# Rotary matmuls two steps behind their projection, a ring of four product buffers, and input, residual and output moved in pieces: one transformer layer on eight cores

## The chip, the cores and the metric

The kernel runs on the 8 cores of one Trainium2 chip. The 16 batch rows are split two per core, and the cores exchange nothing. The metric is the device time in microseconds (us) of the slowest core.

## What is computed

A layer norm of x feeds two branches, causal attention with rotary embedding (16 heads of 64) and a gated channel mix, and both are added to x:

```python
xn = _layernorm(x, axis=-1)
K, Q, V = jnp.split(xn @ W_kqv.T, 3, axis=-1)     # each to (b, h, L, d), h=16, d=64
Q, K = _rope(Q, pos, THETA), _rope(K, pos, THETA)
scores = where(causal, einsum('bhqd,bhkd->bhqk', Q, K) / sqrt(d), min)
attn = einsum('bhqk,bhkd->bhqd', softmax(scores), V)  ->  @ W_o.T
x_prev = xn shifted by one token
xr, xk = mu_r * xn + (1 - mu_r) * x_prev, mu_k * xn + (1 - mu_k) * x_prev
ffn = sigmoid(xr @ W_r) * (square(relu(xk @ W_k)) @ W_v)
out = x + attn + ffn          # x: (16, 2048, 1024), float32
```

## The kernel before

Each core works through 8 **blocks** (2 sequences of 4 blocks of 512 tokens, `b` = 0 to 7, J = `b % 4`). Channels lie on the 128 partitions in 8 chunks, tokens on the free axis. Every block has 64 **steps**. In a step TensorE (PE) makes the scores of one unit (a head and 128 query rows against all earlier keys, so 1 chunk of 512 keys at J = 0 and 4 at J = 3), a part of the probability times V product of an older set of units (`pv`), and one **filler**: 8 matmuls of 128x512 of a projection (16 of 256 columns for V). `fillers()` is the table that says which filler stands at which step. Of block b it runs K and V 4 to 7 at steps 0 to 7, the output projection O of block b-1 at 10 to 13 and 19 to 22, Q 4 to 7 at 14 to 18, the gate projections r and k, the sums `s` (step 27) and `q` (step 35) for the layer norm of block b+1, K 0 to 3 of block b+1 at 40 to 43, its V and Q at 46 to 56, and the second channel-mix product v up to step 60. A prologue of some 20 steps prepares block 0; eight O fillers close the last block.

Each engine has a loop over the same steps, written out by hand, and they meet by semaphores. In a step VectorE (DVE) takes the row maximum of the scores (L797, or L802 and L807 at J = 3), then takes the filler's result out of PSUM (`take`). ScalarE (ACT) computes the exponential (`soft`, L877 and L881) and takes the fillers r, k and V. SyncE (SP) issues, in order, the DMA transposes of the probabilities (`pt<-pbuf`, L407), weight loads and stores and the rotary maps. GpSimd (POOL) widens the reciprocals (L467), squares and gates, and issues the DMAs that cast or accumulate: first-use weight loads (L444), the input x (L451), the residual add of x onto `f2` (L483) and the output store (L489).

**Rotary.** For a K or Q filler of step g, VectorE multiplies the result by the sine and the cosine map into a pair of buffers in `rt` (L748, L749; L752, L753 for Q), two pairs in turn. At step g+1 PE adds the two products by an identity and a swap matrix into the filler's own PSUM bank (`rope`, L605, L606), and ACT copies the sum to `ktil` or `q` (L915). Only then may the bank be written again (`a_rope`).

**Banks.** Scores have six PSUM banks, `pv` one. Fillers take banks 4, 5 and 7 in turn in the prologue, at J = 0 and J = 1; at J = 2 and J = 3 the scores need 4 and 5, and every filler uses bank 7. At J = 3 the filler is cut in two: its first half stands ahead of the second pair of score chunks, its second half behind.

**Bulk transfers.** x of block b+1 (2 MB in float32, cast to bf16) is loaded by one DMA after the last Q filler (step 19). `s` waits for all of it. The residual add (2 MB read) is two DMAs after the last v filler (step 61). The output of block b-1 (2 MB) is one DMA after its last O filler (step 23).

Of the kernel before, what the change touches and what calls it, by code (L numbers as in the profile page):

```python
# [18 lines left out]
CH = C // 128  # L19
# [206 lines left out]

def last_on_bank(bank, i):

    for k in range(i - 1, -1, -1):
        if BANK[k] == bank:  # L230
            return k
    return -1

# [13 lines left out]
def build_program():  # L247
# [67 lines left out]
    f33 = f3[:].rearrange("p (c t) -> p c t", c=CH)  # L315
    by_sin = [rt[:][:, 1024 * i:1024 * i + 512] for i in range(2)]
    by_cos = [rt[:][:, 1024 * i + 512:1024 * i + 1024] for i in range(2)]
    rtw = rt[:].bitcast(F32)
# [18 lines left out]
    d_r = [sem(f"d_r{i}") for i in range(2)]  # L337
    d_mu, d_x, d_map, d_y, d_res = (sem("d_" + n) for n in ("mu", "x", "map", "y", "res"))

# [37 lines left out]
    def sync(e):  # L377
# [41 lines left out]
        for g in range(FIRST, LAST):  # L419
# [11 lines left out]
            for S in range(len(SETS)):  # L431
                if rec_step(S) + 1 == g:
                    r_turn(S)
        e.wait_ge(d_y, 16 * NBLK)


    def gpsimd(e):
# [7 lines left out]

        def x_load(b):
            if b > 0:
                e.wait_ge(p_fl, filled("Q", b - 1, 7))
                e.wait_ge(v_xt, b)
                e.wait_ge(d_x, 16 * b)  # L450
            e.dma_start(out=xn3[:, :, 1:513], in_=x_h[b // NJ, b % NJ].rearrange("p (c t) -> p c t", c=CH)  # L451
                        ).then_inc(d_x, 16)

        def x_sq(b, c):
            e.wait_ge(d_x, 16 * (b + 1))
            if b > 1:
                e.wait_ge(d_y, 16 * (b - 1))
            e.tensor_tensor(out=f23[b % 2][:, c, :], in0=xn3[:, c, 1:513], in1=xn3[:, c, 1:513], op=OP.mult  # L458
                            ).then_inc(g_sq, 1)
# [19 lines left out]

        def residual(b):  # L480
            e.wait_ge(v_fl, evac("v", b, 7))
            for half in range(2):
                e.dma_start(out=f2[b % 2][:][:, 2048 * half:2048 * half + 2048],  # L483
                            in_=x_h[b // NJ, b % NJ][:, 2048 * half:2048 * half + 2048],
                            accum_op=OP.add).then_inc(d_res, 16)
# [5 lines left out]
        x_load(0)  # L491
        for g in range(FIRST, LAST):
# [30 lines left out]
            for b in range(NBLK):  # L523
                for c in range(CH):
                    if sq_step(b, c) == g:
                        x_sq(b, c)
                if b < LASTB and step_of("Q", b, 7) + 1 == g:
                    x_load(b + 1)
                if step_of("v", b, 7) + 1 == g:
                    residual(b)  # L530
                if step_of("O", b, 7) + 1 == g:
                    y_store(b)
        e.wait_ge(d_y, 16 * NBLK)


    def tensor(e):
        def wait_bank(i):

            k = last_on_bank(BANK[i], i)
            if k >= 0 and FILL[k][1] in "KQ":  # L540
                e.wait_ge(a_rope, rope_count(k))
            elif k >= 0:
                e.wait_ge(a_fl if by_act(FILL[k][1]) else v_fl, evac_count(k))
            if BANK[i] < 6 and FILL[i][0] >= 64 * NBLK:
                e.wait_ge(a_exp, parts_before(NBLK))
            elif BANK[i] < 6 and FILL[i][0] >= 64 * NJ:
                e.wait_ge(a_exp, parts_before(NJ) - 2)

        def filler(i, half):
            st, kind, b, n = FILL[i]  # L550
            out = bank(BANK[i])
            if half == 0:
                wait_bank(i)
                if kind == "s":
                    e.wait_ge(d_x, 16 * (b + 1))
# [44 lines left out]
        def rope(i):  # L600
            R = rope_count(i)
            e.wait_ge(v_fl, evac_count(i))
            if R == 1:
                e.wait_ge(g_init, 9)
            e.matmul(bank(BANK[i]), ident[:], by_cos[R % 2], start=True, stop=False)  # L605
            e.matmul(bank(BANK[i]), swap[:], by_sin[R % 2], start=False, stop=True).then_inc(p_rope, 1)  # L606

# [17 lines left out]
        def score_wait(b, u, part):  # L625
# [6 lines left out]
            elif b:  # L632
                early = (1, 1, 0, 0)[k] if J == 0 else (2, 0)[k] if J == 1 else 0 if J == 2 else (1, 0, 0)[k]
                e.wait_ge(a_exp, pb - early)
                if J == 2 and k == 1:
                    end = max(i for i, f in enumerate(FILL) if f[0] < 64 * b)
                    for bk in (4, 5):
                        i = last_on_bank(bk, end + 1)
                        if FILL[i][1] in "KQ":
                            e.wait_ge(a_rope, rope_count(i))  # L640
                        e.wait_ge(a_fl if by_act(FILL[i][1]) else v_fl, evac_count(i))

# [25 lines left out]
        for g in range(FIRST, LAST):  # L668
# [3 lines left out]
            if live:  # L672
# [18 lines left out]
            if live and J == 3:  # L691
                score_wait(b, u, 1)
                scores(b, u, (2, 3), 2 * ((2 * u + 1) % 3))
            if g in AT:
                filler(AT[g], 1)


    def vector(e):
# [25 lines left out]
        def take(i):  # L724
# [5 lines left out]
            if kind in "KQ":  # L730
                if n % 4 == 0:
                    e.wait_ge(d_map, 16 * (b + 1))
                if rope_count(i) > 2:
                    e.wait_ge(p_rope, rope_count(i) - 2)
            if kind == "O" and n == 0:
                e.wait_ge(d_res, 32 * (b + 1))
            e.wait_ge(p_fl, i + 1)
# [8 lines left out]
            elif kind == "K":  # L746
                R = rope_count(i) % 2
                e.tensor_tensor(out=by_sin[R], in0=src, in1=smap, op=OP.mult)  # L748
                e.tensor_tensor(out=by_cos[R], in0=src, in1=cmap, op=OP.mult).then_inc(v_fl, 1)  # L749
            elif kind == "Q":  # L750
                R = rope_count(i) % 2
                e.scalar_tensor_tensor(out=by_sin[R], in0=src, scalar=0.125, in1=smap, op0=OP.mult, op1=OP.mult)  # L752
# [112 lines left out]
    def scalar(e):  # L865
# [144 lines left out]
```

## Time and profile before

| what | us |
|---|---|
| median of 3 runs | 2107.33 |
| lowest and highest of them | 2064.03, 2130.61 |
| the profiled execution | 2046.41 |
| its span, first to last instruction, slowest core (0) | 2044.8 |
| spans of the other seven cores | 1996.7 to 2042.5 |
| blocks 0 to 3 in the trace of core 0, by the first row maximum of each | 82.4, 259.9, 474.8, 731.4 (end 1063.6) |
| blocks 4 to 7 | 1063.6, 1243.7, 1458.5, 1715.9 (end 2044.8) |

Durations below come from the one profiled execution, which was some 3% quicker than the median of the three runs. A wait is written as the engine with the buffer and line that was late, an arrow, and what ended the wait. PE's time is at two clock levels: a granted clock of 1.00 is 2.4 GHz, 0.50 is 1.2 GHz, and a value between is the mix in a stretch.

### The profile page before, as it was taken

How to read it: one execution, taken by the hardware profiler on the slowest of the kernel's cores; microseconds unless marked ns; L12 is line 12 of the kernel's file. 1: busy time of each engine (PE TensorE's matmuls, PEld its weight loads, DVE VectorE, ACT ScalarE, POOL GpSimd, SP SyncE). 2: the span in 40 equal slices, each digit the busy share in tenths (PEclk: the TensorE clock that was granted, in tenths of full speed). 3: DMA queues.
4: the chain of work that ended last, by engine and by line, in shares of the span. 5: the costliest groups of instructions: out<-in, count | busy, mean ns of one | idle time of the engine just before them, and what ended most of it. 6: DMA issues, size and time to landing. Idle time of an engine off the chain costs nothing.

```text
span 2044.8 us, 31967 instructions; the slowest of 8 cores (1996.7 to 2044.8 us)
## 1 busy us (share of the span) xinstructions
PE 1581.3 (77%) x8832; PEld 683.1 (33%) x8832; DVE 1208.2 (59%) x1746; ACT 865.6 (42%) x1632; POOL 291.4 (14%) x362
## 2 busy tenths in 40 slices
PE   3667877886888868787768987888788887877784
PEld 1323432342333423232324333334243342323332
DVE  3436565656566667476565646565664766765662
ACT  0233343443445436354433433444343543545651
POOL 3115011400031000030000400040001300001100
PEclk8998999897899979888879998999798997988877
DMA  8799899866898878876784747897779886778885
GB/s 142 114 158 189 170 149 209 173 151 119 165 224 159 155 133 173 188 155 139 149 149 114 202 123 111 156 213 155 135 154 217 169 156 135 155 162 178 156 149 113
DMA packets 684810, 323.02 MB, mean 158 GB/s; under 512 B 613968, under 2 KB 650848, under 8 KB 683616
## 3 DMA queue, kind: packets, MB, share of 16 engines
q1 hardware_dynamic: 643712, 272.72, 65.9%
q0 software_dynamic: 40928, 48.25, 15.3%
q8 instruction: 80, 1.31, 0.3%
q14 instruction: 90, 0.74, 0.1%
HBM read 169.88 MB, written 31.46 MB: 98 GB/s over the span
## 4 chain that ended last, share of the span: by engine, by line
PE 49%; DVE 12%; DMA 11%; issue 11%; SPq 8%; ACT 6%; POOL 2%; DVEq 0%; ACTq 0%; POOLq 0%
PE ps L595 26%; PE ps L616 7%; DMA pt<-pbuf 7%; SPq L407 6%; PE ps L583 6%; PE ps L662 4%; PE ps L605 2%; DMA xn<-x 2%; DVE nm L797 2%; DVE rt L749 1%; DVE rt L753 1%; POOL f L458 1%; DVE xn L717 1%; PE ps L606 1%; ACT pbuf L883 1%
## 5 line engine op out<-in xcount | busy, mean ns | idle before, releaser
L877 ACT ACTIVATE pbuf<-ps,nm 128x128 bf16<-128x128 f32 (+11 forms) x384 | 365.2, 952 | 327.6 <-DVE nm L797 252.5
L797 DVE TENSOR_REDUCE nm<-ps 128x1 f32<-128x128 f32 (+11 forms) x384 | 388.4, 1016 | 170.4 <-PE ps L621 168.3
L616 PE MATMUL ps<-ktil,q 64*128 64x512 bf16 (+3 forms) x1280 | 367.5, 374 | 106.9 <-ACT pbuf L877 64.2
L595 PE MATMUL ps<-f,wbuf 128*128 128x512 bf16 x1536 | 396.1, 398 | 26.4 <-ACT tmp L902 9.4
L595 PE MATMUL ps<-xn,wbuf 128*128 128x512 bf16 x1024 | 303.4, 443 | 72.8 <-ACT ktil L915 33.2
L807 DVE TENSOR_SCALAR_CACHE_REDUCE ps<-ps,nm 128x640 f32<-128x640 f32 (+3 forms) x128 | 139.8, 1093 | 180.7 <-PE ps L621 177.3
L467 POOL CAST rb<-rec 128x256 bf16<-128x256 f32 (+1 forms) x96 | 49.4, 514 | 1316.4 <-DVE rec L823 1316.4
L881 ACT ACTIVATE pbuf<-ps,nm 128x1024 bf16<-128x1024 f32 x128 | 142.5, 1113 | 220.8 <-DVE ps L807 207.1
L662 PE MATMUL ps<-pt,vtok 128*64 128x256 bf16 (+2 forms) x2048 | 180.3, 309 | 70.1 <-DMA pt<-pbuf 60.8
L616 PEld LDWEIGHTS ps<-ktil,q 64*128 64x128 bf16 x1280 | 83.0, 96 | 390.9 <-issue 377.1
L595 PEld LDWEIGHTS ps<-f,wbuf 128*128 128x128 bf16 x1536 | 135.5, 100 | 211.6 <-issue 81.5
L595 PEld LDWEIGHTS ps<-xn,wbuf 128*128 128x128 bf16 x1024 | 102.4, 108 | 236.7 <-issue 163.0
L802 DVE TENSOR_REDUCE nm<-ps 128x1 f32<-128x1024 f32 x128 | 156.0, 1219 | 10.5 <-PE ps L616 10.2
L662 PEld LDWEIGHTS ps<-pt,vtok 128*64 128x64 bf16 x2048 | 106.8, 119 | 119.9 <-issue 105.7
L595 PE MATMUL ps<-attn,wbuf 128*128 128x512 bf16 x512 | 127.1, 389 | 21.5 <-DVE f L758 11.5
L605 PE MATMUL ps<-rt,ident 128*128 128x512 bf16 x128 | 51.2, 400 | 112.1 <-DVE rt L749 57.7
L583 PE MATMUL ps<-wbuf,xn 128*128 128x256 bf16 x1024 | 125.4, 274 | 7.6 <-ACT ktil L915 4.4
L883 ACT ACTIVATE pbuf<-ps,nm 128x640 bf16<-128x640 f32 (+3 forms) x128 | 121.3, 947 | 0.0
L620 PE MATMUL ps<-mtile,sel 64*128 64x128 bf16 x512 | 114.4, 225 | 0.0
L748 DVE TENSOR_TENSOR rt<-ps,mapblk 128x512 bf16<-128x512 f32 x64 | 44.2, 691 | 115.6 <-PE ps L595 115.6
L915 ACT ACTIVATE ktil<-ps 128x512 bf16<-128x512 f32 x64 | 38.1, 596 | 162.8 <-PE ps L606 162.8
L583 PEld LDWEIGHTS ps<-wbuf,xn 128*128 128x128 bf16 x1024 | 95.0, 98 | 31.6 <-issue 17.4
(69 smaller groups left out, 1493.9 us busy)
## 6 DMA issues: line engine op xcount, KB each, us to landing
wbuf<-wtmp SPq DMA_DIRECT2D x196, 512.0 KB, 4.2
y<-f POOLq DMA_DIRECT2D x8, 2048.0 KB, 10.2
wtmp<-wbuf SPq DMA_DIRECT2D x28, 512.0 KB, 6.4
xn<-x POOLq DMA_DIRECT2D x8, 1024.0 KB, 12.2
pt<-pbuf SPq DMA_TRANSPOSE x512, 4.1
f<-x POOLq DMA_DIRECT2D x16, 512.0 KB, 11.9
wbuf<-wkqvt POOLq DMA_DIRECT2D x12, 512.0 KB, 10.2
mapblk<-ropemaps SPq DMA_DIRECT2D x8, 512.0 KB, 7.7
```

The costliest lines, as they stand in the source:

```text
L407: e.dma_start_transpose(out=pt_set(b, s)[:, j, 0:kext // 128, 128 * tl:128 * tl + 128], in_=p_slot(b, u)[:, 0:kext]).then_inc(d_p[U % 6], 16)
L583: mm = e.matmul(out[:, 256 * half:256 * half + 256], xn3[:, ci, 1 + 128 * tt:129 + 128 * tt], wb[:, ci, :], start=(ci == 0), stop=(ci == C ...
L595: mm = e.matmul(out, wb[:, ci, 128 * fc2:128 * fc2 + 128], rhs, start=(ci == 0), stop=(ci == CH - 1))
L616: mm = e.matmul(ps[:, co:co + N], qs, kt3[r:r + 64, h // 2, 512 * chn:512 * chn + N], start=True, stop=not D)
L620: e.matmul(ps[:, c:c + 128], sel[r:r + 64, 64:192], mtile[r:r + 64, 64:192], start=False, stop=False)
L662: mm = e.matmul(ps[64 * j:64 * j + 64, 512 * 6 + qs:512 * 6 + qh], vt3[:, kti, 64 * (h0 + j):64 * (h0 + j) + 64], pt_set(b, s)[:, j, kti, ...
L797: e.tensor_reduce(out=nm[:, u:u + 1], in_=ps[:, co:co + kext], axis=AX.X, op=OP.max, negate=True).then_inc(v_max, 1)
L802: e.tensor_reduce(out=nm0[:, u:u + 1], in_=ps[:, c0:c0 + 1024], axis=AX.X, op=OP.max, negate=True).then_inc(v_max, 1)
L807: e.tensor_scalar(out=ps[:, c1:c1 + k1], in0=ps[:, c1:c1 + k1], scalar1=-1.0, scalar2=nm0[:, u:u + 1], op0=OP.mult, op1=OP.min, accum_out= ...
L877: e.activation(P[:, 0:kext], ps[:, co:co + kext], AF.Exp, bias=nm[:, u:u + 1], scale=1.0, accum_out=l0[:, u:u + 1]).then_inc(a_exp, 1)
L881: e.activation(P[:, 0:1024], ps[:, c0:c0 + 1024], AF.Exp, bias=nm[:, u:u + 1], scale=1.0, accum_out=l0[:, u:u + 1]).then_inc(a_exp, 1)
L883: e.activation(P[:, 1024:kext], ps[:, c1:c1 + k1], AF.Exp, bias=nm[:, u:u + 1], scale=-1.0, accum_out=l1[:, u:u + 1]).then_inc(a_exp, 1)
```

## The change

Four edits.

1. `rope` moves from one step after its filler to two (`rope_step(i)`), on PE and on ACT, and stands ahead of `pv` instead of behind it. The ring of product pairs in `rt` grows from two to four. The wait for a bank now follows the last use of it, filler or rotary sum (`use_before`), so a rotary sum in a one-bank block also waits for the later filler's result to be taken out.
2. At J = 3, in a step with a rotary sum, both halves of the filler stand behind the second pair of score chunks.
3. x is loaded in 4 pieces at steps 19, 21, 23 and 25, the residual is added in 8 pieces at steps 47, 49, 52, 54, 60, 62, 64 and 66, the output is stored in 4 pieces, each a step after its second O filler (12, 14, 21, 23). Each piece has its own semaphore. `s` waits for all four pieces of x, the squares and the O fillers' results for their own.
4. The end of the program waits for the four output semaphores.

```diff
+def rope_step(i):
+    return FILL[i][0] + 2
...
+def use_before(bank, g, is_filler):
+    for st, what, i in reversed(USES):
+        if (st, what) < (g, is_filler) and BANK[i] == bank:
+            return what, i
+    return None
...
+def x_step(b, p):
+    return FIRST if b == 0 else step_of("Q", b - 1, 7) + 1 + 2 * p
...
+def res_step(b, n):
+    return (64 * b + 47 + 2 * n + (n > 1)) if n < 4 else 64 * b + 60 + 2 * (n - 4)
...
-    by_sin = [rt[:][:, 1024 * i:1024 * i + 512] for i in range(2)]
+    by_sin = [rt[:][:, 1024 * i:1024 * i + 512] for i in range(4)]
...
-            e.dma_start(out=xn3[:, :, 1:513], in_=x_h[b // NJ, b % NJ].rearrange("p (c t) -> p c t", c=CH)
-                        ).then_inc(d_x, 16)
+            e.dma_start(out=xn3[:, 2 * p:2 * p + 2, 1:513],
+                        in_=x_h[b // NJ, b % NJ].rearrange("p (c t) -> p c t", c=CH)[:, 2 * p:2 * p + 2, :]
+                        ).then_inc(d_x[p], 16)
...
-        def residual(b):
-            e.wait_ge(v_fl, evac("v", b, 7))
-            for half in range(2):
-                e.dma_start(out=f2[b % 2][:][:, 2048 * half:2048 * half + 2048],
+        def residual(b, n):
+            e.wait_ge(v_fl, evac("v", b, n))
+            e.dma_start(out=f2[b % 2][:][:, 512 * n:512 * n + 512],
...
-        def y_store(b):
-            e.wait_ge(v_fl, evac("O", b, 7))
-            e.dma_start(out=y_h[b // NJ, b % NJ], in_=f2[b % 2][:]).then_inc(d_y, 16)
+        def y_store(b, p):
+            e.wait_ge(v_fl, evac("O", b, 2 * p + 1))
+            e.dma_start(out=y_h[b // NJ, b % NJ][:, 1024 * p:1024 * p + 1024],
+                        in_=f2[b % 2][:][:, 1024 * p:1024 * p + 1024]).then_inc(d_y[p], 16)
...
         def rope(i):
             R = rope_count(i)
             e.wait_ge(v_fl, evac_count(i))
+            wait_use(BANK[i], rope_step(i), 0)
...
+            if g in ROPE_AT:
+                rope(ROPE_AT[g])
             for S in range(len(SETS)):
                 if PVS[S] <= g < PVS[S] + DUR[SETS[S][0] % NJ]:
                     pv(S, g - PVS[S])
-            if g - 1 in AT and FILL[AT[g - 1]][1] in "KQ":
-                rope(AT[g - 1])
-            if g in AT:
+            late = g in ROPE_AT and live and J == 3
+            if g in AT and not late:
                 filler(AT[g], 0)
             if live and J == 3:
                 score_wait(b, u, 1)
                 scores(b, u, (2, 3), 2 * ((2 * u + 1) % 3))
+            if g in AT and late:
+                filler(AT[g], 0)
...
-                if rope_count(i) > 2:
-                    e.wait_ge(p_rope, rope_count(i) - 2)
-            if kind == "O" and n == 0:
-                e.wait_ge(d_res, 32 * (b + 1))
+                if rope_count(i) > 4:
+                    e.wait_ge(p_rope, rope_count(i) - 4)
+            if kind == "O":
+                e.wait_ge(d_res[n], 16 * (b + 1))
...
-            if g in AT and FILL[AT[g]][1] in "KQ":
-                rope_out(AT[g])
+            if g + 1 in ROPE_AT:
+                rope_out(ROPE_AT[g + 1])
```

**Order on PE, block 0, steps 1 and 2.** `ktil,q` rows are scores, `mtile,sel` the causal mask, `xn,wbuf` a K filler, `rt` the rotary sum. Before:

```order
L616 MATMUL ps<-ktil,q 128x128
L620 MATMUL ps<-mtile,sel 128x128
L621 MATMUL ps<-mtile,sel 128x64
L605 MATMUL ps<-rt,ident 128x512
L606 MATMUL ps<-rt,swap 128x512
L595 MATMUL ps<-xn,wbuf 128x512 x8
L616 MATMUL ps<-ktil,q 128x256
L620 MATMUL ps<-mtile,sel 128x128
L621 MATMUL ps<-mtile,sel 128x64
L605 MATMUL ps<-rt,ident 128x512
L606 MATMUL ps<-rt,swap 128x512
L595 MATMUL ps<-xn,wbuf 128x512 x8
```

After, the same place:

```order
L650 MATMUL ps<-ktil,q 128x128
L654 MATMUL ps<-mtile,sel 128x128
L655 MATMUL ps<-mtile,sel 128x64
L628 MATMUL ps<-xn,wbuf 128x512 x8
L650 MATMUL ps<-ktil,q 128x256
L654 MATMUL ps<-mtile,sel 128x128
L655 MATMUL ps<-mtile,sel 128x64
L639 MATMUL ps<-rt,ident 128x512
L640 MATMUL ps<-rt,swap 128x512
L628 MATMUL ps<-xn,wbuf 128x512 x8
L650 MATMUL ps<-ktil,q 128x256
L654 MATMUL ps<-mtile,sel 128x128
```

The rotary sum of step 0's filler has left step 1, and the first one stands in step 2, so a whole filler lies between it and the filler it belongs to.

**Order on PE at J = 3, the first rotary sum of block 3.** Before:

```order
L605 MATMUL ps<-rt,ident 128x512
L606 MATMUL ps<-rt,swap 128x512
L595 MATMUL ps<-xn,wbuf 128x512 x4
L616 MATMUL ps<-ktil,q 128x512
L616 MATMUL ps<-ktil,q 128x128
L620 MATMUL ps<-mtile,sel 128x128
L621 MATMUL ps<-mtile,sel 128x64
L595 MATMUL ps<-xn,wbuf 128x512 x4
```

After (one step later, unit 2):

```order
L639 MATMUL ps<-rt,ident 128x512
L640 MATMUL ps<-rt,swap 128x512
L650 MATMUL ps<-ktil,q 128x512
L650 MATMUL ps<-ktil,q 128x256
L654 MATMUL ps<-mtile,sel 128x128
L655 MATMUL ps<-mtile,sel 128x64
L628 MATMUL ps<-xn,wbuf 128x512 x8
```

The filler, in two halves around the scores before, is one row of 8 behind them.

**Order on POOL, block 1, around steps 12 to 26.** `xn<-x` is the input of block 2, `y<-f` the output of block 0, `f<-tmp` a gate, `rb<-rec` the widening. Before:

```order
L467 CAST rb<-rec 128x512
L451 DMA xn<-x 128x8x512
L489 DMA y<-f 128x4096
L475 TENSOR_SCALAR f<-tmp 128x512
L467 CAST rb<-rec 128x512
L475 TENSOR_SCALAR f<-tmp 128x512 x3
L458 TENSOR_TENSOR f<-xn 128x512 x2
```

After:

```order
L510 DMA y<-f 128x1024 x2
L489 CAST rb<-rec 128x512
L472 DMA xn<-x 128x2x512
L510 DMA y<-f 128x1024
L472 DMA xn<-x 128x2x512
L510 DMA y<-f 128x1024
L472 DMA xn<-x 128x2x512
L497 TENSOR_SCALAR f<-tmp 128x512
L489 CAST rb<-rec 128x512
L497 TENSOR_SCALAR f<-tmp 128x512
L472 DMA xn<-x 128x2x512
L497 TENSOR_SCALAR f<-tmp 128x512 x2
```

One load and one store have become four and four, set between the gates and the widening.

## Rows read from the trace of the kernel before

**Rows 1.** Busy time by stretch: blocks 0, 1, 3, after a burst, between bursts

```profile
core 0: us, PE busy (x) PEld busy (x) DVE busy (x) ACT busy (x) POOL busy (x), PEclk, DMA share, GB/s
82.40:259.90 177.50, 132.53 (x739) 59.52 (x740) 93.81 (x164) 61.99 (x172) 42.60 (x47) 0.91 0.97 163
259.90:474.80 214.90, 168.23 (x934) 73.88 (x934) 129.91 (x175) 90.07 (x172) 36.01 (x40) 0.94 0.93 169
...
731.40:1063.60 332.20, 254.99 (x1418) 101.63 (x1417) 211.19 (x334) 162.20 (x301) 33.10 (x44) 0.86 0.78 154
724.00:744.00 20.00, 11.49 (x48) 4.04 (x49) 13.25 (x17) 6.34 (x11) 2.07 (x3) 0.67 1.01 158
300.00:320.00 20.00, 17.41 (x95) 6.87 (x93) 13.09 (x18) 8.24 (x16) 0.91 (x1) 1.00 1.27 219
```

**Rows 2.** Waits over the whole span: us in total, times, longest

```profile
PE ps L662 <- DMA pt<-pbuf: 60.8, 16, 13.4
...
PE ps L595 <- ACT ktil L915: 36.4, 24, 5.3
...
PE ps L595 <- ACT q L915: 24.9, 24, 1.3
```

**Rows 3.** Waits of PE in blocks 0 and 1

```profile
PE ps L605 <- DVE rt L749: 19.2, 15, 4.5
...
PE ps L605 <- DVE rt L753: 16.1, 16, 1.4
```

**Rows 4.** Waits of PE in blocks 4 and 5

```profile
PE ps L605 <- DVE rt L749: 17.0, 14, 5.2
PE ps L605 <- DVE rt L753: 15.8, 16, 1.2
```

**Rows 5.** Waits of PE before block 0

```profile
PE ps L572 <- DMA xn<-x: 16.1, 1, 16.1
...
PE ps L605 <- DVE rt L749: 6.3, 4, 1.6
PE ps L605 <- DVE rt L753: 6.2, 4, 1.5
```

**Rows 6.** Timeline at the residual add and start of block 5: start us, us

```profile
1237.37 1.82 POOL L483 DMA_DIRECT2D f<-x  x2 [6.07 <-DVE f L756]
...
1238.90 21.90 SPq L407 DMA_TRANSPOSE pt<-pbuf  x5
...
1240.87 3.59 PE L595 MATMUL ps<-xn,wbuf 128*128 128x512 bf16 x8
...
1246.50 1.91 PE L595 MATMUL ps<-xn,wbuf 128*128 128x512 bf16 x8
...
1258.17 0.80 PE L616 MATMUL ps<-ktil,q 64*128 64x512 bf16 x2 [9.77 <-ACT pbuf L877]
```

**Rows 7.** Waits of PE after the first residual add

```profile
PE ps L616 <- ACT pbuf L877: 7.0, 2, 4.8
```

**Rows 8.** Waits of PE after the seventh residual add

```profile
PE ps L616 <- ACT pbuf L877: 4.3, 2, 2.4
PE ps L595 <- ACT ktil L915: 3.1, 1, 3.1
```

**Rows 9.** Waits of PE after the first output store

```profile
PE ps L662 <- DMA pt<-pbuf: 13.4, 1, 13.4
```

**Rows 10.** Timeline at the second input load

```profile
135.81 0.88 POOL L451 DMA_DIRECT2D xn<-x  x1
...
158.71 3.57 PE L572 MATMUL ps<-xn,ones 128*128 128x512 bf16 x8 [17.40 <-DMA xn<-x]
158.99 0.93 POOL L444 DMA_DIRECT2D wbuf<-wkt  x1 [21.65 <-DMA wtmp<-wbuf]
```

**Rows 11.** Timeline of the end

```profile
2017.67 3.12 PE L662 MATMUL ps<-pt,vtok 128*64 128x256 bf16 x32 [13.39 <-DMA pt<-pbuf]
```

**Rows 12.** The output store: issue ns, landing

```profile
DMA to landing us min/median/max: 6.5/10.2/20.5
```

More of the change, by code:

```diff
@@ L224, in rope_count @@
     return ROPES.index(i) + 1
[L227 to L232, printed above, removed]
+def rope_step(i):
+    return FILL[i][0] + 2
+ROPE_AT = {rope_step(i): i for i in ROPES}
+USES = sorted([(FILL[i][0], 1, i) for i in range(len(FILL))] + [(rope_step(i), 0, i) for i in ROPES])
+def use_before(bank, g, is_filler):
[7 more added lines that the diff above has]
+    return (64 * b + 47 + 2 * n + (n > 1)) if n < 4 else 64 * b + 60 + 2 * (n - 4)
 def sq_step(b, c):
@@ L315, in build_program @@
     f33 = f3[:].rearrange("p (c t) -> p c t", c=CH)
-    by_sin = [rt[:][:, 1024 * i:1024 * i + 512] for i in range(2)]
-    by_cos = [rt[:][:, 1024 * i + 512:1024 * i + 1024] for i in range(2)]
+    by_sin = [rt[:][:, 1024 * i:1024 * i + 512] for i in range(4)]
+    by_cos = [rt[:][:, 1024 * i + 512:1024 * i + 1024] for i in range(4)]
     rtw = rt[:].bitcast(F32)
@@ L337, in build_program @@
     d_r = [sem(f"d_r{i}") for i in range(2)]
-    d_mu, d_x, d_map, d_y, d_res = (sem("d_" + n) for n in ("mu", "x", "map", "y", "res"))
+    d_x = [sem(f"d_x{i}") for i in range(4)]
+    d_y = [sem(f"d_y{i}") for i in range(4)]
+    d_res = [sem(f"d_res{i}") for i in range(CH)]
+    d_mu, d_map = sem("d_mu"), sem("d_map")
     p_fl, p_qk, p_pv, p_rope = sem("p_fl"), sem("p_qk"), sem("p_pv"), sem("p_rope")
@@ L433, in sync @@
                     r_turn(S)
-        e.wait_ge(d_y, 16 * NBLK)
+        for p in range(4):
+            e.wait_ge(d_y[p], 16 * NBLK)
     def gpsimd(e):
@@ L444, in load_cast, with x_load @@
             e.dma_start(out=wb3[w % NSLOT], in_=src).then_inc(d_wc[w % NSLOT], 16)
-        def x_load(b):
+        def x_load(b, p):
             if b > 0:
@@ L478, in gate @@
                 e.tensor_tensor(out=f13[:, n, :], in0=f13[:, n, :], in1=f13[:, n, :], op=OP.mult).then_inc(g_f, 1)
-        def residual(b):
-            e.wait_ge(v_fl, evac("v", b, 7))
-            for half in range(2):
-                e.dma_start(out=f2[b % 2][:][:, 2048 * half:2048 * half + 2048],
-                            in_=x_h[b // NJ, b % NJ][:, 2048 * half:2048 * half + 2048],
-                            accum_op=OP.add).then_inc(d_res, 16)
-        def y_store(b):
-            e.wait_ge(v_fl, evac("O", b, 7))
-            e.dma_start(out=y_h[b // NJ, b % NJ], in_=f2[b % 2][:]).then_inc(d_y, 16)
-        x_load(0)
+        def residual(b, n):
+            e.wait_ge(v_fl, evac("v", b, n))
+            e.dma_start(out=f2[b % 2][:][:, 512 * n:512 * n + 512],
+                        in_=x_h[b // NJ, b % NJ][:, 512 * n:512 * n + 512],
+                        accum_op=OP.add).then_inc(d_res[n], 16)
+        def y_store(b, p):
+            e.wait_ge(v_fl, evac("O", b, 2 * p + 1))
+            e.dma_start(out=y_h[b // NJ, b % NJ][:, 1024 * p:1024 * p + 1024],
+                        in_=f2[b % 2][:][:, 1024 * p:1024 * p + 1024]).then_inc(d_y[p], 16)
+        for p in range(4):
+            x_load(0, p)
         for g in range(FIRST, LAST):
@@ L526, in gpsimd, with wait_use @@
                         x_sq(b, c)
[L527 to L533, printed above, removed]
-    def tensor(e):
-        def wait_bank(i):
[L539 to L543, printed above, removed]
+                for p in range(4):
+                    if b > 0 and x_step(b, p) == g:
+                        x_load(b, p)
+                    if step_of("O", b, 2 * p + 1) + 1 == g:
+                        y_store(b, p)
+                for n in range(CH):
+                    if res_step(b, n) == g:
+                        residual(b, n)
+        for p in range(4):
+            e.wait_ge(d_y[p], 16 * NBLK)
+    def tensor(e):
+        def wait_use(bk, g, is_filler):
+            use = use_before(bk, g, is_filler)
+            if use is None:
+                return
+            what, k = use
+            if what == 0:
+                e.wait_ge(a_rope, rope_count(k))
+            else:
+                e.wait_ge(a_fl if by_act(FILL[k][1]) else v_fl, evac_count(k))
+        def wait_bank(i):
+            wait_use(BANK[i], FILL[i][0], 1)
             if BANK[i] < 6 and FILL[i][0] >= 64 * NBLK:
@@ L554, in filler @@
                 if kind == "s":
-                    e.wait_ge(d_x, 16 * (b + 1))
+                    for p in range(4):
+                        e.wait_ge(d_x[p], 16 * (b + 1))
                     if b == 0:
@@ L602, in rope @@
             e.wait_ge(v_fl, evac_count(i))
+            wait_use(BANK[i], rope_step(i), 0)
             if R == 1:
                 e.wait_ge(g_init, 9)
-            e.matmul(bank(BANK[i]), ident[:], by_cos[R % 2], start=True, stop=False)
-            e.matmul(bank(BANK[i]), swap[:], by_sin[R % 2], start=False, stop=True).then_inc(p_rope, 1)
+            e.matmul(bank(BANK[i]), ident[:], by_cos[R % 4], start=True, stop=False)
+            e.matmul(bank(BANK[i]), swap[:], by_sin[R % 4], start=False, stop=True).then_inc(p_rope, 1)
         def scores(b, u, chunks, base):
@@ L635, in score_wait @@
                 if J == 2 and k == 1:
-                    end = max(i for i, f in enumerate(FILL) if f[0] < 64 * b)
                     for bk in (4, 5):
[L638 to L641, printed above, removed]
+                        wait_use(bk, 64 * b, 0)
         def pv(S, part):
@@ L746, in take @@
             elif kind == "K":
-                R = rope_count(i) % 2
+                R = rope_count(i) % 4
                 e.tensor_tensor(out=by_sin[R], in0=src, in1=smap, op=OP.mult)
```

8 lines of the change are left out of this document (4 added, 4 removed).

## The prediction

> **What bounds the kernel now.** I read the cores first: all eight spans lie within 48 us, so core 0 stands for them. Then the busy time by block. TensorE (PE) is busy 133 of 178 us in block 0, 168 of 215 in block 1 and 255 of 332 in block 3; VectorE, next, 94, 130 and 211 [rows 1]. PE is the pace, and what can be won is its idle time, some 45 us of a block and 77 of block 3, and time at the low clock. So I asked next what ended PE's waits, by block.
>
> Three kinds matter here. (1) The rotary sum waits for the two VectorE products made from the filler just ahead of it: 19.2 + 16.1 us in blocks 0 and 1, 17.0 + 15.8 in blocks 4 and 5, 6.3 + 6.2 in the prologue [rows 3 to 5]. That is 16 + 16 waits, about 1.1 us each, in each pair of blocks. (2) In the one-bank blocks (J = 2, 3) the next filler waits until ScalarE has copied the rotary sum out: 36.4 + 24.9 us [rows 2]. (3) The probability transposes come late after a bulk transfer. In block 5 the residual add is issued at 1237.4; the five transposes behind it hold SyncE's queue for 21.9 us, and PE idles 9.8 us at 1258 [rows 6]. After the first add PE waits 7.0 us, after the seventh 4.3 + 3.1 [rows 7, 8], after the first output store 13.4 [rows 9]. Across the run PE waits 60.8 us for transposes directly [rows 2].
>
> The clock belongs to it. Between bursts, 300 to 320, it is granted in full, although the DMA share is 1.27; after an add, 724 to 744, the mean is 0.67, the mix of 2.4 and 1.2 GHz, with PE idle for 8.5 of the 20 us [rows 1]. Eight matmuls take 3.59 us at the low level and 1.91 at the high [rows 6]. The Trainium skill, "TensorE: Matmul & The Clock Gate", section on the warm-up mystery, puts it that the throttled clock is the default and activity releases it; by that rule a stall costs again after it ends, and the trace agrees by the 0.67.
>
> **The change part by part.** Sums are against the profiled execution, 2046.4 us, of which the span is 2044.8.
>
> (a) *Rotary sums at three banks.* A whole filler (1.91 us) now lies between a projection and its sum, against some 1.4 us of products. The 68.1 us of blocks 0, 1, 4 and 5 hold one wait of 4.5, where VectorE is behind with the mixes at a block's start, and one of 5.2 just after a burst [rows 3, 4]; 58 are left. In blocks 1, 4 and 5, some 42 of these, I take 80% as gained, 33 us: VectorE has row maximum, products and mix in steps 1 to 4, nearly PE's step, and keeps some. In the prologue and block 0, 12.5 + 17 = 29 us, I take half, 15, because the input load follows there on first-use weight loads that wait for weight stores, not on PE. Bounds: 0, if VectorE or DMA is the hidden pace, and 81, if all goes. Value 48.
>
> (b) *The residual add in eight pieces.* Seven adds lie inside the run (the eighth is in (f)). The waits shown give 7.0, 9.8 and 7.4 us, mean 8.1, times seven 57. The same bytes are spread over 20 steps, 55 us or more, so that a transpose meets an eighth of an add. I take 60%, 34 us. Below, the pieces could hurt as much as the burst (0); above 57 plus the clock. At the low clock eight matmuls lose 1.7 us; some four such groups follow a burst, 7 us, over seven bursts 47, much of it kept low by the rotary waits that stay. I take 10 (0 to 45).
>
> (c) *Input and output in pieces.* Of the 60.8 us of direct transpose waits, 13.4 are the end [rows 2, 11]; of the 47 left most follow an output store or an input load. Half of the store now goes 10 steps earlier, but the other half runs in the same steps as the four input pieces, so the burst is halved, not gone. I take a third, 16 (−10 to 40).
>
> (d) *One-bank blocks.* The sum now stands ahead of the probability products, which cover ScalarE's copy, and at J = 3 the scores stand between sum and filler as well. Of the 61.3 us of kind (2) some 16 belong to bursts, counted in (b); of 45 I take half, 23. The other side: bank 7 is used by the later filler in between, so the sum still waits for VectorE, no longer covered by the probability products. Bounds −10 and 45.
>
> (e) *New waits.* In a one-bank block the second filler of a group waits for the first to be taken out, which I estimate at 0.5 us, half of a wait of kind (1), and there are 14 groups: 7 us (0 to 20). The fourth input piece is issued at step 25 and `s` stands at 27. Two steps are 5.6 us in a J = 0 block (177.5 / 64 each [rows 1]); the store, four times the size of an output piece, lands after 6.5 at the least and 10.2 in the middle [rows 12], and I give a piece 7. That is 1.4 us late, at most 10 over the seven blocks; I take 9 (0 to 50). In block 0 the piece stands behind the weight load that waited 21.7 us for its store [rows 10]; the 17.4 us before `s` stay. Together −16. POOL gets 96 more DMA issues at 0.9 us or less (two adds took 1.82 [rows 6]), 86 us; it is busy 33 to 43 us in a block [rows 1] and hides them.
>
> (f) *Start and end.* Squares start on the first piece of x; the 16.1 us before `s` stay, since it waits for all [rows 5]; I take 3. The last store is a quarter, of 6.5 us at least [rows 12]: 3. The 13.4 us before the last probability product [rows 11] lose the burst of the eighth add: 6. Together 12 (0 to 20).
>
> Sum: 48 + 34 + 10 + 16 + 23 − 16 + 12 = 127 us. 2046 − 127 = 1919, a factor 0.938. Times the lowest run shown (2064) that is 1936, times the median (2107) 1976. I state 1945, between the profile and the runs, nearer to the quick ones: 26 above the sum.
>
> The Trainium skill, "DMA: Bandwidth & Descriptors", section Bandwidth, speaks against (b) and (c): "Batch DMAs to ≥1 MiB". A piece of the add reads 256 KB. By that rule bulk time grows; what that would make here is rival A. No row of this case shows a piece of this size under load.
>
> **Rivals.**
>
> A. *Pieces stall as bursts do.* Transposes meet more transfers, each with its own fixed part, and (b) and (c) give nothing, (f) without its 6. For it: the DMA share is 0.93 to 0.97 in blocks 0 and 1 [rows 1], there is no slack for longer transfers. Against: at 300 to 320 a share of 1.27 goes with a full clock [rows 1], so it is the burst, not the load. Saved: 48 + 23 − 16 + 6 = 61 us; 2046 − 61 = 1985, 3.0% under, and with the same 26 us that my forecast lies above its profile 2011.
>
> B. *Everything goes and the clock follows.* (a) 65, (b) 50 + 25, (c) 30, (d) 30, (e) −10, (f) 14: 204 us, 1842 in the profile, 1868 in runs. For it: long stalls feed the low clock. Against: a wait gone uncovers ScalarE's exponentials and VectorE.
>
> C. *PE is not the pace where it matters*: the waits move to the score rings, and some 30 us remain: 2016, 1.5% under, 2042 in runs. For it: VectorE is at 64% in block 3 [rows 1]. Against: it is at 53% in block 0.
>
> D. *Slower: the single bank.* Place: the 14 groups of K and Q fillers at J = 2 and 3. A sum waits for the later filler's products without cover, and the next filler for the sum. If this adds 1.4 us (a pair of products) at each of some 5 steps of a group and holds PE at the low clock there, 1.7 us a filler, it costs 14 × 5 × 3.1 = 217 us. Less the 48 + 34 + 10 + 16 − 9 + 12 = 111 of the rest that is 106 slower, 2152. It decides from 111 + 41 = 152 us on, 2.2 us a step. Against: before, the same steps already paid a wait for VectorE and one for ScalarE.
>
> **How the numbers follow.** Forecast 0.47, A 0.24, B 0.16, C 0.08, D 0.05. The time is the forecast's. The range takes most of A and B, and the middle of the bounds of (a) to (c), 1865 to 2035. About 2% is what a measurement of this kernel can tell. Faster by over 2% hold the forecast, A and B, 0.87; within 2% most of C and a little of D and A; slower the rest: 0.87, 0.09, 0.04.
>
> **What would show it.** Right: waits of the rotary sum under 5 us per pair of three-bank blocks after their first; no transpose wait above 5 us after an add; mean clock above 0.92 in blocks 1 and 5; 17 us still before `s` in block 0. Wrong: PE waits for `xn<-x` in every block (e); SyncE's queue held in many small pieces that sum to the same (A); waits of scores for ScalarE up by as much as the rotary waits fell (C); rotary waits doubled in blocks 2, 3, 6, 7 at a lower clock (D).

## The result and the profile after

The changed kernel takes 1948.99 us (median of 4 runs, 1941.55 to 1955.02); before, now with a fourth run, takes 2085.68. By the runs that compare it is 0.947 of before, 95% interval 0.9423 to 0.9517. The profiled execution has spans of 1911.2 to 1940.0 us, on core 6 the longest. (Some executions of every kernel here are some per cent longer with one group of four cores at a lower clock; the ratios leave them out.)

The busy time by stretch of the changed kernel, blocks 0 to 3, with the same columns as [rows 1]:

```profile
core 6: us, PE busy (x) PEld busy (x) DVE busy (x) ACT busy (x) POOL busy (x), PEclk, DMA share, GB/s
68.30:234.20 165.90, 129.06 (x715) 58.63 (x727) 89.25 (x164) 62.55 (x172) 49.64 (x55) 0.89 1.07 177
234.20:433.60 199.40, 165.50 (x918) 73.59 (x935) 129.71 (x174) 91.47 (x172) 44.70 (x52) 0.94 1.06 189
433.60:690.10 256.50, 199.45 (x1202) 93.83 (x1222) 163.45 (x189) 118.10 (x171) 42.12 (x56) 0.93 0.85 164
690.10:1003.70 313.60, 244.76 (x1396) 102.49 (x1417) 213.05 (x333) 162.59 (x301) 41.80 (x56) 0.88 0.84 164
```

Blocks 0, 1 and 3 are shorter by 12, 16 and 19 us than in [rows 1]; block 2, with 256.5, is as long as the 256.6 that the table of the kernel before gives. Gains sit in the three-bank blocks and in block 3, the J = 3 block with the late filler, and not in the other one-bank block.

What PE waited for, over the whole span of the changed kernel (us, times, longest; L605 is the sum `s`, L639 the rotary sum, L628 a filler, L650 scores, L692 probability products; "ACT q" and "ACT ktil" are the copies of the rotary sum):

```profile
PE ps L605 <- DMA xn<-x: 79.2, 8, 23.8
PE ps L650 <- ACT pbuf L910: 58.5, 43, 4.7
...
PE ps L692 <- DMA pt<-pbuf: 34.4, 12, 8.8
PE ps L639 <- DVE rt L782: 22.3, 22, 2.3
PE ps L639 <- DVE rt L786: 18.0, 20, 1.3
PE ps L628 <- ACT q L948: 15.7, 19, 2.1
...
PE ps L628 <- ACT ktil L948: 10.6, 14, 1.1
PE ps L628 <- DVE rt L782: 8.2, 7, 2.1
...
PE ps L628 <- DVE rt L786: 6.3, 6, 1.3
```

and in blocks 0 and 1 alone, against [rows 3]:

```profile
PE ps L605 <- DMA xn<-x: 36.2, 2, 23.8
...
PE ps L639 <- DVE rt L782: 2.3, 1, 2.3
```

The 19.2 + 16.1 us of rotary waits there are 2.3, one wait, at the block's start. The transpose waits fell from 60.8 [rows 2] to 34.4. The copy's waits fell from 36.4 + 24.9 to 10.6 + 15.7. Two rows of fillers that wait for `rt` are all but new, 8.2 + 6.3 (0.7 + 0.7 before): in a one-bank block a filler now waits until the filler before it has been taken out. And one row has grown: the wait before `s` for the input, from 33.5 to 79.2. Its place in block 0, in the timeline (start us, duration us), POOL and then PE:

```profile
114.91 2.14 POOL L472 DMA_DIRECT2D xn<-x  x3
...
133.99 0.94 POOL L465 DMA_DIRECT2D wbuf<-wkt  x1 [16.28 <-DMA wtmp<-wbuf]
...
136.10 0.77 POOL L472 DMA_DIRECT2D xn<-x  x1
```

```profile
143.68 2.76 PE L605 MATMUL ps<-xn,ones 128*128 128x512 bf16 x6 [23.81 <-DMA xn<-x]
```

Three pieces go out together, because POOL was late; then POOL waits 16.3 us for a weight store, and only then can it issue the fourth piece, which lands within 7.6 us as PE stands there for 23.8.

**One table for all kernels.** In each trace I took, for each of the eight cores, the first row maximum of each block as its start, and averaged over the cores, us. "low" is the time at 1.2 GHz. The waits are PE's: `x` for the input, `pt` for transposes, "sum" before a rotary sum, "copy" for its copy, "exp" of scores for ScalarE.

```
kernel           start  b0    b1    b2    b3    b4    b5    b6    b7    low  x  pt sum copy exp  span
before            82   174   213   254   331   182   210   255   331   440  27  58 110  66  102  2034
changed           68   163   197   257   313   165   190   254   319   377  70  34  45  29  101  1926
rope_only         69   157   201   254   316   164   193   250   325   371  28  53  44  29  123  1929
pieces_only       81   179   206   257   328   184   206   256   327   408  67  36 123  53   96  2025
x_whole           70   158   199   247   316   156   186   249   319   359  29  39  45  30  106  1901
x_at_once         68   161   200   249   317   156   186   247   320   355  31  36  44  30  109  1904
q_first           68   157   196   252   308   154   186   249   321   347  20  37  46  27  110  1892
q_first_x_whole   70   159   201   250   312   154   184   248   319   349  20  46  46  27  110  1896
x_y_whole         70   162   206   250   314   159   190   250   319   362  32  49  45  30  114  1919
no_late           68   165   200   260   332   165   190   255   329   456  71  37  46  44   99  1964
sum_behind_pv     68   166   204   257   311   163   190   256   316   377  70  38  26  48  108  1931
ring_of_two       68   166   200   259   315   164   190   256   321   397  70  38  44  29  105  1938
all_late_q_first  68   157   197   251   315   154   185   247   331   337  21  32  47  26  166  1904
rotary_no_add     69   159   196   252   312   160   189   252   315   344  28  49  45  30  108  1903
```

These are single executions, and not all on one chip. `rope_only`, `pieces_only`, `x_whole` and `q_first` ran on one, where the kernel before has a mean span of 2038 us; the other experiments ran on another, where it has 2043. So 5 us between rows of two chips are no difference of the kernels. The row of the changed kernel is the quickest of its four runs, whose mean span is 1932.

Ratios below are to the kernel before on the same chip, with the 95% interval.

### The profile page after: what moved, and what is told of

It reads as the page before. It is cut to its first block, busy times and chain, and to the rows that moved or that the text cites. A ratio compares the mean times of both kernels' runs of the same rounds, so it can differ in the third digit from the quotient of the medians.

```text
span 1940.0 us, 32276 instructions; the slowest of 8 cores (1911.2 to 1940.0 us)
## 1 busy us (share of the span) xinstructions
PE 1533.8 (79%) x8690; PEld 683.0 (35%) x8832; DVE 1204.3 (62%) x1746; ACT 870.6 (45%) x1632; POOL 360.3 (19%) x458
## 4 chain that ended last, share of the span: by engine, by line
PE 53%; issue 12%; DVE 12%; DMA 10%; ACT 6%; SPq 5%; POOL 2%; DVEq 0%; another core or an unknown queue 0%; ACTq 0%; POOLq 0%
PE ps L628 28%; PE ps L650 8%; PE ps L616 5%; PE ps L692 5%; DMA xn<-x 4%; SPq L427 4%; DMA pt<-pbuf 3%; DVE nm L830 2%; PE ps L639 2%; PE ps L605 2%; ACT pbuf L910 1%; DVE xn L750 1%; PE ps L640 1%; POOL f L480 1%; ACT pbuf L916 1%
## 5 line engine op out<-in xcount | busy, mean ns | idle before, releaser
L650 PE MATMUL ps<-ktil,q 64*128 64x512 bf16 (+3 forms) x1280 | 363.3, 370 | 104.4 <-ACT pbuf L910 58.5
L628 PE MATMUL ps<-f,wbuf 128*128 128x512 bf16 x1469 | 384.7, 400 | 36.3 <-ACT tmp L935 9.8
L628 PE MATMUL ps<-xn,wbuf 128*128 128x512 bf16 x985 | 272.9, 420 | 60.2 <-DVE xn L753 12.9
L650 PEld LDWEIGHTS ps<-ktil,q 64*128 64x128 bf16 x1280 | 82.5, 95 | 377.0 <-issue 360.4
L692 PE MATMUL ps<-pt,vtok 128*64 128x256 bf16 (+2 forms) x2048 | 178.2, 306 | 44.7 <-DMA pt<-pbuf 34.4
L628 PEld LDWEIGHTS ps<-f,wbuf 128*128 128x128 bf16 x1536 | 136.8, 101 | 214.3 <-issue 82.7
L628 PEld LDWEIGHTS ps<-xn,wbuf 128*128 128x128 bf16 x1024 | 99.1, 105 | 194.2 <-issue 109.0
L692 PEld LDWEIGHTS ps<-pt,vtok 128*64 128x64 bf16 x2048 | 106.5, 118 | 106.5 <-issue 95.7
L628 PE MATMUL ps<-attn,wbuf 128*128 128x512 bf16 x498 | 124.9, 392 | 18.5 <-DVE f L791 7.5
L935 ACT ACTIVATE tmp<-ps 128x512 f32<-128x512 f32 x64 | 38.2, 597 | 164.4 <-PE ps L628 137.5
L655 PE MATMUL ps<-mtile,sel 64*128 64x64 bf16 x512 | 98.7, 194 | 0.0
L803 DVE SCALAR_TENSOR_TENSOR f<-f,mu2s,xn 128x512 bf16<-128x512 bf16 x128 | 92.5, 745 | 0.0
```

The lines of the kernel that those rows point to most:

```text
L628: mm = e.matmul(out, wb[:, ci, 128 * fc2:128 * fc2 + 128], rhs, start=(ci == 0), stop=(ci == CH - 1))
L650: mm = e.matmul(ps[:, co:co + N], qs, kt3[r:r + 64, h // 2, 512 * chn:512 * chn + N], start=True, stop=not D)
L655: mm = e.matmul(ps[:, c + 64:c + 128], sel[r:r + 64, 0:128], mtile[r:r + 64, 64:128], start=False, stop=True)
L692: mm = e.matmul(ps[64 * j:64 * j + 64, 512 * 6 + qs:512 * 6 + qh], vt3[:, kti, 64 * (h0 + j):64 * (h0 + j) + 64], pt_set(b, s)[:, j, kti, ...
```

## The experiments

The edits are shown in short, not line by line.

### The rotary part alone

The changed kernel with the three transfers in their old form and place; the ring, the two steps, `use_before` and the late filler stay.

```diff
-            e.dma_start(out=xn3[:, 2 * p:2 * p + 2, 1:513], ...        # 4 pieces, steps 19 to 25
+            e.dma_start(out=xn3[:, :, 1:513], ...                      # one, step 19
-            residual(b, n) at res_step(b, n)
+            residual(b), two halves, at step_of("v", b, 7) + 1
-            y_store(b, p) at step_of("O", b, 2 * p + 1) + 1
+            y_store(b) at step_of("O", b, 7) + 1
```

> Rotary part of the change alone (two steps behind, ring of four, late filler at J = 3); input, residual and output whole as before. Theory 1, the two halves of the change add up and each works through its own waits: the rotary waits of the three-bank blocks fall from 68 us to under 8, the transposes keep some 55 us of direct waits, ratio to before 0.965 to 0.975. Theory 2, the bulk transfers are the pace of blocks 0, 1, 4 and 5 and PE's gain is given back in front of s and behind the bursts: ratio 0.985 to 1.0, with more than 60 us of waits for xn<-x.

Measured 0.9467 (0.9437 to 0.9498), the whole gain, outside what both theories said. The mean span falls by 105 us: 13 ahead of block 0, 17, 12, 18 and 17 in blocks 0, 1, 4 and 5, 15 and 6 in blocks 3 and 7, 5 in block 6, none in block 2. PE waited 66 us less before sums and 37 less for copies, 103 in all. Nothing of it was given back at the transfers: the waits for x stayed at 28, those for transposes fell by 5. Only the score waits rose, by 21. The time at the low clock fell by 69 us, and 47 of these lie in the one-bank blocks 2, 3, 6 and 7 (306.1 to 259.5), 19 in blocks 0, 1, 4 and 5 (111.1 to 92.5).

### The pieces alone

Input, residual and output in pieces, the rotary sum one step behind its filler, two pairs.

```diff
-    return FILL[i][0] + 2          # rope_step
+    return FILL[i][0] + 1
-            late = g in ROPE_AT and live and J == 3
+            late = False
-    by_cos[R % 4], by_sin[R % 4]; rope() ahead of pv()
+    by_cos[R % 2], by_sin[R % 2]; rope() behind pv()
```

> Transfers in pieces alone, rotary sums one step behind with a ring of two as before. Theory 1: direct waits for transposes fall from 61 to some 35 us and the score waits after an add by some 30, but the waits for xn<-x rise from 33 to 60 or more; ratio 0.97 to 0.985. Theory 2 (the pieces carry the whole gain, the rotary part nothing): ratio 0.95.

Measured 0.9939 (0.9915 to 0.9964), less than either theory gave. The waits are those of theory 1: transposes 58 to 36, x 27 to 67. But the score waits fell by 7 only, where 30 were expected, and the waits before the rotary sums rose by 13 as those for copies fell by 13. So the terms that had been priced from bursts had to be looked at one by one.

### The input whole, and the input at once

```diff
# x_whole
-            e.dma_start(out=xn3[:, 2 * p:2 * p + 2, 1:513], ...        # x_load(b, p), p = 0 to 3
+            e.dma_start(out=xn3[:, :, 1:513], ...                      # x_load(b, 0)
# x_at_once
-    return FIRST if b == 0 else step_of("Q", b - 1, 7) + 1 + 2 * p
+    return FIRST if b == 0 else step_of("Q", b - 1, 7) + 1 + 0 * p
```

> The changed kernel with the input again in one DMA at step 19, residual and output still in pieces. Theory 1, the last input piece is issued too late: waits for xn<-x in blocks 0 to 6 fall from 64 us to 25 to 35, some 8 to 15 us of transpose waits come back, ratio to before 0.93 to 0.94. Theory 2, the load is limited by the DMA engines whatever its form: the waits stay at 60 or more, ratio 0.947 or above.

Measured 0.9322 (0.9265 to 0.938): the change without its input pieces is faster than the change. The waits for x fall from 70 to 29 us on the mean of the cores and the transposes take 5 back. On the slowest core only two of the waits are left, the start and block 0:

```profile
PE ps L603 <- DMA xn<-x: 28.5, 2, 15.1
```

> The changed kernel with its four input pieces issued together at step 19. Theory 1, the pieces lose by their late issue: waits for xn<-x in the blocks fall from 64 us to about the 13 to 16 of the whole load, ratio to before near 0.932 (the input in one DMA). Theory 2, they lose by being pieces (smaller packets, more fixed parts): the waits stay over 40 us, ratio 0.943 to 0.95.

The four pieces sent together at step 19 act as the whole: waits for x 31 us, mean span 1904 against 1901. The two comparable runs are 1911.37 and 1919.34 against 2057.55 and 2062.14 of before, a ratio of 0.930, for which no interval was given. The trace of POOL shows the four issued together, 0.7 us each:

```profile
112.52 0.92 POOL L465 DMA_DIRECT2D wbuf<-wkt  x1 [11.96 <-DMA wtmp<-wbuf]
...
117.17 2.87 POOL L472 DMA_DIRECT2D xn<-x  x4
```

So the pieces lost by being issued late, not by being pieces, and in block 0 by standing in POOL's queue behind a weight load.

### Q ahead of O

```diff
-    order = [..., ("r", 0, 2), ("O", 0, 4), ("Q", 4, 8), ("O", 4, 8), ...
+    order = [..., ("r", 0, 2), ("Q", 4, 8), ("O", 0, 4), ("O", 4, 8), ...
```

> The changed kernel with fillers Q 4 to 7 ahead of O 0 to 3 in each block, so that the input pieces start at step 15 instead of 19 and s stays at 27. Theory 1 (issued too late): the waits for xn<-x fall from 64 to under 20 us outside the start, ratio 0.92 to 0.935. Theory 2 (limited by the DMA engines): block 0 keeps over 15 us and the others little changed, ratio 0.945 or above.

Measured 0.9264 (0.922 to 0.9309), the fastest kernel of the study: median 1911.01 us. x is loaded from step 14 (not 15, as the expectation has it), as the last Q filler is then at 13. The wait for x, slowest core:

```profile
PE ps L605 <- DMA xn<-x: 16.6, 2, 15.1
```

15.1 are the start, 1.4 to 1.5 block 0: the 23.8 us there were no limit of the DMA engines.

> Q 4 to 7 ahead of O 0 to 3, and the input in one DMA at step 15; residual and output in pieces. Theory 1: once the load starts four steps earlier its form decides nothing in front of s, and one burst costs what the pieces cost: ratio 0.922 to 0.93, within half a per cent of the pieces (0.926). Theory 2, spreading the input does spare the transposes: the direct waits for transposes rise by 5 us or more over those of q_first, ratio 0.93 to 0.935.

Measured 0.9286 (0.9246 to 0.9326), the intervals overlap. Direct waits for transposes rise from 37 to 46 us, as theory 2 said. The mean span is 5 us longer, which is what the two chips differ by for the kernel before. So spread input spares transposes, and no gain of time by it is shown.

### Which of residual and output

```diff
# on top of x_whole
-            y_store(b, p) at step_of("O", b, 2 * p + 1) + 1
+            y_store(b) at step_of("O", b, 7) + 1
```

> The changed kernel with input and output whole, only the residual add in pieces. Against the rotary part alone (0.947) and residual and output in pieces (0.932). Theory 1, the residual add was the costlier burst, as the prediction had it (34 + 10 us against 16 with the input): ratio 0.934 to 0.938. Theory 2, the store is the costlier: ratio 0.942 to 0.947.

Measured 0.9404 (0.9287 to 0.9521), too wide a range for either. The mean spans say: 1929 with all three whole, 1919 with the add in pieces, 1901 with the output in pieces too: 10 us by the add, 18 by the output. That order is not shown. `x_y_whole` ran on the other chip, and two of its cores took 224 and 231 us for block 1, the other six 193 to 206. With the mean span over all comparable runs, as a ratio to before on the same chip (0.948, 0.939, 0.933), it is 17 us by the add and 14 by the output. The prediction had 44 and at most 16.

> The rotary part alone (input, output whole) with the residual add left out, so that x is missing from the output; an upper bound for what any form of the add can give. Theory 1, most of the score waits at a block's start belong to the change of block and its score ring, not to the add: the waits of 4.7 us at the starts of blocks 2 and 6 stay, and the ratio is 0.93 to 0.942 against 0.947 with the add. Theory 2, the add's burst makes them, as the prediction had it: they go, and the ratio is below 0.925.

This kernel leaves the residual add out: no x in the output. 0.9321 (0.926 to 0.9383) against 0.9467. So 26 us of mean span, 30 by the ratios, is all that any form of the add can give here, of which the pieces took 10 to 17; and 10 of the 26 lie in block 7, which holds the eighth add, of term (f). The waits that I had counted to the add are for the larger part still there without it. From 8 us before to 20 us after the start of a block, over the seven changes of block and on the mean of the cores, PE waits 73 us in `rope_only`, 53 without an add and 55 in the changed kernel. PE at the start of block 2, without any add (window 424 to 433), and in the changed kernel (427 to 436):

```profile
PE ps L643 <- ACT pbuf L901: 5.7, 2, 4.2
```

```profile
PE ps L650 <- ACT pbuf L910: 4.7, 1, 4.7
```

I put these down to the change of block: there the score ring changes its shape and the first scores wait for the last exponentials of the block before. No run took that change away. At blocks 1 and 5 it is otherwise: there the score waits fall from 9.5 and 8.9 us in `rope_only` to 2.9 and 3.0 without the add (mean of the cores). Where [rows 6] had 9.8, at the start of block 5, the kernel without an add has, on its slowest core (1149.7 to 1177.7):

```profile
PE ps L643 <- ACT pbuf L901: 3.3, 3, 2.2
```

The low clock there is only in part the add's too: in the 20 us that [rows 1] gives 0.67 for, at the start of block 3, the mean of the cores is 0.66 before and 0.77 without any add.

### The late filler, the sum's place, the ring

```diff
# no_late
-            late = g in ROPE_AT and live and J == 3
+            late = False
```

> The changed kernel without the late filler: at J = 3 the first half of the filler stands ahead of the second pair of scores again, also in steps with a rotary sum. Theory 1, the late filler is what makes blocks 3 and 7 gain: they lose 8 to 15 us and 3 to 7 us of it, the waits for the copied rotary sum rise by 8 to 12 us, ratio to before 0.952 to 0.957. Theory 2, the gain of blocks 3 and 7 is the sum's place ahead of the probability products and the clock: ratio 0.945 to 0.95.

Measured 0.9603 (0.9517 to 0.969). Blocks 3 and 7 lose 19 and 10 us against the changed kernel, more than theory 1 gave, so all of block 3's gain hangs on this one line. The waits for copies rise by 15 us over the run. The rest is clock. PE's idle time in block 3 rises by 10.7 us (66.0 to 76.7, mean of the cores) and its time at the low level by 18.0 (74.3 to 92.3); at half speed 18 us cost up to 9, and 10.7 + 9 is the 19. Block 3 of this kernel and then of the changed one:

```profile
711.20:1042.90 331.70, 257.68 (x1418) 102.68 (x1417) 211.73 (x334) 161.94 (x301) 41.27 (x56) 0.86 0.81 154
```

```profile
690.10:1003.70 313.60, 244.76 (x1396) 102.49 (x1417) 213.05 (x333) 162.59 (x301) 41.80 (x56) 0.88 0.84 164
```

PE is busy 13 us longer with the same matmuls, at 0.86 instead of 0.88. (The low time of this kernel in block 0 is also 28 us above the changed one's, in a block that the edit doesn't touch; the profile is the slower for it, and I don't count that.)

```diff
# sum_behind_pv
-            rope(ROPE_AT[g]) ahead of the loop over pv()
+            rope(ROPE_AT[g]) behind it
```

> The changed kernel with the rotary sum behind the probability products again (two steps late, late filler kept). Theory 1, at one bank the place ahead of the products hides ScalarE's copy behind them: the waits for the copy rise by 8 us or more, blocks 2, 3, 6, 7 longer by 3 us or more each, ratio to before 0.953 to 0.96. Theory 2, with the late filler the place decides nothing: the wait moves from the copy to the sum and back, ratio 0.945 to 0.95.

Measured 0.942 (0.9353 to 0.9487), which holds the changed kernel's 0.947. The wait moves and nothing else is told apart: before sums 45 to 26 us, for copies 29 to 48. Term (d)'s first reason, that the products would cover the copy, is true of the copy and paid at the sum.

```diff
# ring_of_two
-    by_cos[R % 4], by_sin[R % 4]; wait for rope_count(i) - 4
+    by_cos[R % 2], by_sin[R % 2]; wait for rope_count(i) - 2
```

> The changed kernel with two product pairs instead of four. Theory 1, the sum of a filler stands on TensorE ahead of the filler two later, whose products reuse the pair, so VectorE never waits for it and the ring gives nothing: ratio 0.943 to 0.951. Theory 2, the ring of four is a part of the gain: ratio above 0.955, with waits of VectorE for the rotary sum.

Measured 0.9455 (0.9408 to 0.9502), the changed kernel's own ratio. Two pairs are enough; VectorE waited for no rotary sum.

```diff
# all_late_q_first, on top of q_first
-            late = g in ROPE_AT and live and J == 3
+            late = live and J == 3
```

> Q 4 to 7 ahead of O 0 to 3, and at J = 3 the whole filler behind the second scores in every step, not only in those with a rotary sum. Theory 1, an undivided filler keeps TensorE's clock up and the second scores early feed VectorE: blocks 3 and 7 lose another 10 to 25 us and the time at the low clock falls by 30 or more, ratio 0.905 to 0.92. Theory 2, only the wait for the copied sum made the late filler pay, and elsewhere the second scores wait for ScalarE's exponentials instead: ratio 0.925 to 0.94.

Measured 0.932 (0.9274 to 0.9366) against 0.926, slower in the mean span by 12 us. Block 3 goes from 308 to 315 and block 7 from 321 to 331; the score waits rise from 110 to 166 us. On the slowest core the row of the second scores, 39.1 us in `q_first`, reads

```profile
PE ps L650 <- ACT pbuf L914: 94.9, 75, 4.2
```

Without a wait to fill, the half filler ahead of the second scores is what covers ScalarE.

## Why the prediction was right, and where it was not

The time came out at 1949 against 1945, and that it came so near is partly luck. The mean span fell by 107 us where the sum said 127, the profiled execution took 1941.6 where the sum said 1919, and the 26 us laid on top made up for it. The terms missed in both directions: the rotary part gave more than its share, and the three transfers in pieces, 51 us in the sum ((b), (c) and the 9 in (e)), gave 3 (1929 to 1926).

- **(a) Rotary sums at three banks, 48 us: too small.** The rotary part took 78 out of the start and blocks 0, 1, 4 and 5 (13 + 17 + 12 + 18 + 17, with rounding). The mechanism was right, the waits are gone but for 2.3 us in blocks 0 and 1 and 1.3 in 4 and 5. Halving the share of the start and of block 0 was wrong: the waits for x did not grow when PE came earlier (27 to 28 us in `rope_only`). And the clock was left out here: 19 us less at the low level in these four blocks, worth up to 9, beside 54 us less of idle time.
- **(b) Residual in pieces, 34 + 10 us: the step that failed.** Its size came from PE's waits after an add [rows 6 to 8], without asking whether they would be there without an add. Most would, 53 of 73 us at the seven changes of block. The kernel without an add gives 26 to 30 us as the ceiling, and the pieces took 10 to 17, against 34 + 10. Of the shown ones only the 9.8 of block 5 [rows 6] did not return; the 7.0 at block 1 stayed in the changed kernel (6.5), though without an add only 2.9 are left there on the mean of the cores.
- **(c) Input and output in pieces, 16 us: mis-sized in both parts.** Output pieces gave 14 to 18 us by themselves, and the transpose waits did fall. The input pieces took back 25 (1926 against 1901), by the waits of (e).
- **(e) New waits, 16 us: the mechanism right, the size wrong.** "I give a piece 7" was short: a piece landed after 9.1 us in the middle and 16.0 at most. The step that failed is that all of it waits in front of `s`, also where the whole load had been hidden: 23.8, 12.4, 5.2, 1.3, 6.9, 10.0 and 4.5 us in the seven blocks of the slowest core, 64 us against 17 before. The prediction named the fourth piece's place in block 0 and then said that the 17.4 us "stay"; they became 23.8. The other half of (e), 7 us for the second filler of a one-bank group, was 14.5 (the rows 8.2 and 6.3 above).
- **(d) One bank, 23 us, less 7 in (e): 27 measured against these 16, the reason wrong.** Block 2 gained nothing. The sum's place gives nothing; in blocks 3 and 7 the late filler gives everything, half by its wait and up to half by the clock. Over the four one-bank blocks of `rope_only` the copies' waits fell by 37 us, but the fillers' own waits for `rt` rose by 14, those for scores by 14 and those before the sums by 3: PE's idle time there fell by only 6 us (256 to 250), and most of the 27 went with the 47 us less at the low clock, worth up to 23.
- **(f) Start and end.** Foreseen 12. The start wait is 15.1 instead of 16.1; the last wait for transposes 8.8 instead of 13.4 [rows 11]; the last store and what follows took 6.1 us (1933.9 to 1940.0) instead of 7.8 (2037.0 to 2044.8). Some 7 together.
- **Rival A** (pieces stall as bursts do) did not come: transpose waits fell by 25 us. The pieces of the add, 256 KB read each, landed in 5.1 us by the median. The Trainium skill, "DMA: Bandwidth & Descriptors", section Bandwidth, whose advice for large transfers stood beside this rival, did not decide the time here. **B** did not come: 107 us went, not 204. **C** has a grain: score waits rose by 21 us in `rope_only`. **D** did not come; in blocks 2 and 6 the time is unchanged, neither lost nor won.

The check named beforehand, "17 us still before `s` in block 0" and "PE waits for `xn<-x` in every block (e)", was the one that found the loss: a named sign of being wrong came true in every block. The sign of the clock could not tell in block 1, where it was 0.94 before and after; in block 5 it went from 0.92 to 0.95.

What stays open: how residual and output divide their 28 to 31 us (the interval of `x_y_whole` spans both), what PE waits for at a change of block once the add is gone, and how much of the clock's recovery is cause rather than company of fewer waits. No experiment held the clock apart from the waits.

## What to carry to other kernels

A wait that follows a burst is not yet the burst's: look for the same wait at a place without one, or leave the transfer out once. A transfer in pieces is as late as its last piece; spread what has slack behind it (stores, adds), and issue at once, or earlier in the order of work, what something waits for. Where a product of another engine feeds PE back, as in the rotary sum, one independent piece of PE work in between removed the wait, as long as that piece had a bank of its own: with one bank the waits before the sums stayed and a new one came. A deeper ring added nothing, as its reader stands ahead of the next writer.

## What was not expected of the hardware

Time at the low clock went with short waits too. In `no_late` the waits for copies rose by 15 us in all, and the time at 1.2 GHz in block 3 rose from 74 to 92 us. A stall of 1 us was worth up to 1.8 us of time there (19 us longer by 10.7 us of idle time), the rest being matmuls at half speed. In `rope_only` some 63 waits of about 1.1 us before rotary sums went, all of them in the prologue or in blocks 0, 1, 4 and 5, and the time at 1.2 GHz fell from 440 to 371 us. But most of that fall, 47 us, lies in the one-bank blocks, where PE's idle time fell by only 6 us; what let the clock rise there is not shown.
